# Attention nodes of a layer chain: sums of weights moved by transfers and divided untransposed

**Profile.** One profiled execution on the slowest core, in us unless ns is written; L12 is line 12 of the kernel. 1 busy time (PEld: TensorE's weight loads), 2 busy tenths in 40 slices (PEclk: granted clock), 3 DMA queues, 4 the chain that ended last, 5 costly groups with the idle time before them and its releaser, 6 DMA issues.

```text
span 3798.0 us, 76821 instructions
## 1 busy us (share of the span) xinstructions
PE 3505.4 (92%) x22284; PEld 1580.5 (42%) x22284; DVE 2880.3 (76%) x5857; ACT 2720.7 (72%) x4962; POOL 1429.4 (38%) x1236
## 2 busy tenths in 40 slices
PE   3898988989649999999999999999999999999997
PEld 2555555555424333333333333333333333333333
DVE  3656566566337888888788888878888888888884
ACT  1655555555416888888788888878888888888886
POOL 2333333333233333345433334543343444333432
PEclk9999999999857999999899999999999999999999
DMA  1000000000134443443334444443433444434331
GB/s 29 9 17 10 17 12 14 17 10 16 32 49 60 61 68 60 62 73 66 68 61 68 60 62 73 69 69 60 66 61 61 73 74 68 65 60 64 60 61 35
DMA packets 165189, 191.85 MB, mean 51 GB/s; under 512 B 34672, under 2 KB 89200, under 8 KB 164736
## 3 DMA queue, kind: packets, MB, share of 16 engines
q1 hardware_dynamic: 150784, 184.45, 29.6%
q10 hardware_dynamic: 13952, 1.87, 0.3%
HBM read 23.66 MB, written 8.44 MB: 8 GB/s over the span
## 4 chain that ended last, share of the span: by engine, by line
PE 60%; DVE 4%; ACT 3%; issue 3%; POOL 1%; DMA 0%; ACTq 0%; DVEq 0%; SPq 0%; POOLq 0%
PE b_ps L1473 23%; PE b_ps L1502 18%; PE b_ps L1455 5%; PE b_ps L1546 3%; DVE b_mx L1258 3%; PE b_ps L1554 2%; PE b_ps L1540 2%; PE b_ps L1526 2%; PE b_ps L1533 2%; ACT b_nrows L1394 1%; ACT b_prob L1362 1%; PE b_ps L1510 1%; PE b_ps L1487 1%; ACT b_xi L1341 1%; DVE b_nm L1266 0%
## 5 line engine op out<-in xcount | busy, mean ns | idle before, releaser
L1258 DVE TENSOR_REDUCE b_mx<-b_ps 128x1 f32<-128x512 f32 x3072 | 1956.3, 684 | 341.2 <-PE b_ps L1473 316.2
L1362 ACT ACTIVATE b_prob<-b_ps 128x512 f32<-128x512 f32 x3072 | 1661.5, 595 | 310.4 <-PE b_ps L1487 300.9
L1473 PE MATMUL b_ps<-b_kst,b_qst 48*128 48x512 f32 x3072 | 1152.4, 455 | 39.8 <-DVE b_mx L1258 25.7
L1487 PE MATMUL b_ps<-b_qst,b_kst 50*128 50x512 f32 x3072 | 1150.5, 451 | 2.6 <-ACT b_prob L1362 2.6
L1473 PEld LDWEIGHTS b_ps<-b_kst,b_qst 48*128 48x128 f32 x3072 | 474.0, 188 | 910.6 <-DVE b_mx L1258 722.9
L1502 PE MATMUL b_ps<-b_prob,b_vaug 128*32 128x512 f32 x6144 | 829.3, 612 | 0.0
L1169 POOL TENSOR_TENSOR b_qp<-b_qf,b_splitter 128x512 f32<-128x512 f32 x96 | 100.0, 1041 | 1079.8 <-ACT b_qf L1378 1079.8
L1487 PEld LDWEIGHTS b_ps<-b_qst,b_kst 50*128 50x128 f32 x3072 | 476.5, 186 | 20.3 <-ACT b_prob L1362 14.3
L555 DVE TENSOR_TENSOR a_hidden<-a_ps,a_dec 128x512 f32<-128x512 f32 x256 | 174.8, 690 | 237.1 <-PE a_ps L753 136.1
L633 ACT ACTIVATE a_absd<-a_ps 128x512 f32<-128x512 f32 x256 | 152.5, 596 | 225.4 <-PE a_ps L742 203.7
L1502 PEld LDWEIGHTS b_ps<-b_prob,b_vaug 128*32 128x32 f32 x6144 | 121.3, 108 | 270.9 <-issue 178.8
(11 more groups left out here) (215 smaller groups left out, 4748.1 us busy)
## 6 DMA issues: line engine op xcount, KB each, us to landing
b_kst<-b_kp SPq DMA_DIRECT2D x576, 128.0 KB, 4.4
b_qst<-b_qp SPq DMA_DIRECT2D x576, 128.0 KB, 4.3
a_x<-in_x SPq DMA_DIRECT2D x16, 256.0 KB, 3.0
x_mid<-a_xn SPq DMA_DIRECT2D x16, 256.0 KB, 2.3
b_xi<-x_mid SPq DMA_DIRECT2D x16, 256.0 KB, 2.8
b_xo<-x_mid SPq DMA_DIRECT2D x16, 256.0 KB, 2.7
out<-b_hx SPq DMA_DIRECT2D x16, 256.0 KB, 2.3
a_modb<-mod_rows SPq DMA_DIRECT2D x16, 192.0 KB, 3.4
```

The source lines that it names most:

```text
L1258: ve.tensor_reduce(mx[s % 2][:, k // CH, k % CH:k % CH + 1], s1_bank[(PAIRS * s + k) % SRING], AX.X, ALU.max).then_inc(max_done.sem, 1)
L1362: ac.activation(prob[n % PRING][:, k % 4, :], s2_bank[(PAIRS * s + k) % SRING], ACT.Exp).then_inc(exp_done.sem, 1)
L1473: pe.matmul(s1_bank[(PAIRS * s + k) % SRING], qst[s % RING][rows, h % 4, c * P:(c + 1) * P].bitcast(FP32R), kst[s % RING][rows, h % 4, :]. ...
L1487: pe.matmul(s2_bank[(PAIRS * s + k) % SRING], kst[s % RING][rows, j, c * P:(c + 1) * P].bitcast(FP32R), qst[s % RING][rows, j, :].bitcast( ...
```

**Old kernel.**

| what | value |
|---|---|
| time, median of 3 runs | 3802.77 us (3788.79 to 3803.64) |
| profiled execution: own time, span | 3799.78 us, 3798.0 us |
| busy over the span: PE, VectorE, ScalarE, GpSimd | 92%, 76%, 72%, 38% |
| granted TensorE clock, mean | 0.963 of full |
| transfers that stack the split keys and queries: number, size, issue to landing | 576 + 576, 128 KB each, 4.4 and 4.3 us |

**Reference program.**

```python
def _mha(q, k, v, wq, wk, wv, wo):
    B, S, d = q.shape
    dh = d // H
    qh = (q @ wq).reshape(B, S, H, dh)
    kh = (k @ wk).reshape(B, S, H, dh)
    vh = (v @ wv).reshape(B, S, H, dh)
    scores = jnp.einsum('bqhd,bkhd->bhqk', qh, kh) / jnp.sqrt(jnp.asarray(dh, q.dtype))
    attn = jax.nn.softmax(scores, axis=-1)
    ctx = jnp.einsum('bhqk,bkhd->bqhd', attn, vh).reshape(B, S, d)
    return ctx @ wo
...
for c in range(NUM_NOD):
    ...
    q = ew[c, 0] * (nodes[in_q] @ We[eq] + be[eq])
    k = ew[c, 1] * (nodes[in_k] @ We[ek] + be[ek])
    v = ew[c, 2] * (nodes[in_v] @ We[ev] + be[ev])
    o = _mha(q, k, v, Wq[c], Wk[c], Wv[c], Wo[c])
    nodes[c] = act_w[c] * o + q
```

**Change tried.** The values of the two groups of four heads now share one block of ones between them, so the second group's sums come out in the 16 partitions below its context rather than above. The context stays as the product leaves it, with channels on partitions. Twelve transfers in each slot bring the sums of weights into one 128 x 512 tile (each sum sixteen times, once for each channel) and the two halves of the context into another. VectorE then takes the reciprocal of the whole tile of sums and multiplies, in one step in half-step 6. The three sets of transposes and ScalarE's copy are gone. The weights are reordered once, at the start, to match.

```diff
--- before.py
+++ after.py
@@ -850,7 +850,7 @@
         wkv = sb("wkv", [P, 2, NODES, D])
         wo = sb("wo", [P, NODES, D])
         edge_q = sb("wq", [P, NODES, D])
-        wkd = sb("wkd", [P, NODES, D])
+        wkd, wvd = sb("wkd", [P, NODES, D]), sb("wvd", [P, NODES, D])
         bv = sb("bv", [P, NODES])
         ps = ctx.enter_context(nc.psum_tensor("w_ps", [P, 8, 512], FP32))
         loaded = ctx.enter_context(nc.semaphore("w_loaded"))
@@ -858,7 +858,7 @@
         M = Steps(sem[0], ["turned", "joined", "biases", "bo"])
         V = Steps(sem[1], ["ordered", "turned", "joined", "biases", "wo", "bo"])
         block = ctx.enter_context(nc.Block())
-        ALL = 16 * (8 + 3 * NODES)
+        ALL = 16 * (7 + MH + 3 * NODES)
 
         def load(eng, dst, src):
             eng.dma_start(dst, src, allow_slow_non_contiguous=True).then_inc(loaded, 16)
@@ -869,7 +869,9 @@
             for c, (edges, _) in enumerate(WIRING):
                 load(sync, edge[:, 0, c, :], a["We"][edges[1]])
                 load(sync, edge[:, 1, c, :], a["We"][edges[2]])
-            load(sync, wo[:], a["Wo"].rearrange("c m n -> m c n"))
+            for g in range(MG):
+                for j in range(4):
+                    load(sync, wo[32 * j + DH * g:32 * j + DH * (g + 1)], a["Wo"].rearrange("c m n -> m c n")[64 * g + DH * j:64 * g + DH * (j + 1)])
             M.start(sync)
             V.start(sync)
             sync.wait_ge(loaded, ALL)
@@ -895,7 +897,7 @@
                     ins = pe.transpose(ps[:, n // 4, (n % 4) * P:(n % 4 + 1) * P], edge[:, k, c, :], ident[:])
             ins.then_inc(M.sig(0, "turned"), 1)
             pe.wait_ge(V.sem[0], V.at("turned", 0))
-            heads = [wkd[:], wkv[:, 1]]
+            heads = [wkd[:], wvd[:]]
             for k in range(2):
                 for c in range(NODES):
                     n = k * NODES + c
@@ -916,7 +918,8 @@
             ve.wait_ge(loaded, ALL)
             for c in range(NODES):
                 for dst, src in ((w["wq"], edge_q), (wkd, wkv[:, 0])):
-                    ins = ve.tensor_copy(dst[:, c, :].rearrange("p (g d j) -> p g d j", g=MG, j=4), src[:, c, :].rearrange("p (g j d) -> p g d j", g=MG, j=4))
+                    ve.tensor_copy(dst[:, c, :].rearrange("p (g d j) -> p g d j", g=MG, j=4), src[:, c, :].rearrange("p (g j d) -> p g d j", g=MG, j=4))
+                ins = ve.tensor_copy(wvd[:, c, :].rearrange("p (j g d) -> p g j d", g=MG, j=4), wkv[:, 1, c, :].rearrange("p (g j d) -> p g j d", g=MG, j=4))
             ins.then_inc(V.sig(0, "ordered"), 1)
             ve.wait_ge(M.sem[0], M.at("turned", 0))
             ve.tensor_copy(edgeT[:].rearrange("p k c n -> p (k c n)"), ps[:, 0:3, :].rearrange("p a n -> p (a n)")).then_inc(V.sig(0, "turned"), 1)
@@ -988,15 +991,14 @@
         qf, kf = sb("qf", [P, T]), sb("kf", [P, T])
         qp, kp = ([sb(f"{n}{i}", [P, 2, T]) for i in range(2)] for n in ("qp", "kp"))
         qst, kst = ([sb(f"{n}{i}", [P, 4, T]) for i in range(RING)] for n in ("qst", "kst"))
-        vaug = [sb(f"vaug{i}", [P, CH, MH, 2 * DH]) for i in range(RING)]
+        vaug = [sb(f"vaug{i}", [P, CH, 4, 3 * DH]) for i in range(RING)]
         mx = [sb(f"mx{i}", [P, MH, CH]) for i in range(2)]
         nm = [sb(f"nm{g}", [P, CH, 2, 4], BF16) for g in range(MG)]
         nrows = sb("nrows", [64, T])
         nrow = [nrows[32 * g:32 * g + 8, :] for g in range(MG)]
         prob = [sb(f"prob{i}", [P, 4, T]) for i in range(PRING)]
         ctxu = [sb(f"ctxu{g}", [P, T]) for g in range(MG)]
-        rden = sb("rden", [P, CH, 4, 1])
-        ctxn, ctxT = sb("ctxn", [P, CH, D]), sb("ctxT", [P, T])
+        dens, ctxn = sb("dens", [P, T]), sb("ctxn", [P, T])
         ps = ctx.enter_context(nc.psum_tensor("b_ps", [P, 8, T], FP32))
         s1_bank = [ps[:, n, :] for n in range(SRING)]
         s2_bank = [ps[:, SRING + n, :] for n in range(SRING)]
@@ -1027,8 +1029,8 @@
 
         UNITS = MG * CH
         s2_done, exp_done, pv_done = count("s2_done", PAIRS), count("exp_done", PAIRS, ahead=2 * SLOTS), count("pv_done", UNITS)
-        ctx_out, ctx_turned, den_inv, ctx_norm = (count(n, MG) for n in ("ctx_out", "ctx_turned", "den_inv", "ctx_norm"))
-        ctx_back, ctxT_ready, o_raw, node_ready = (count(n, 1) for n in ("ctx_back", "ctxT_ready", "o_raw", "node_ready"))
+        ctx_out, den_moved, ctx_moved = count("ctx_out", MG), count("den_moved", 4, by=16), count("ctx_moved", 8, by=16)
+        den_inv, ctx_norm, o_raw, node_ready = (count(n, 1) for n in ("den_inv", "ctx_norm", "o_raw", "node_ready"))
         N_CONST = 16 * 3
         block = ctx.enter_context(nc.Block())
 
@@ -1097,6 +1099,20 @@
                 row = GROUP_ROWS * g + SROWS
                 sync.dma_start(qst[s % RING][row:row + 2], nrow[g]).then_inc(max_stacked[g].sem, 16)
 
+            def move_dens(it, s):
+                sync.wait_ge(ctx_out.sem, ctx_out.at(it, s, 0))
+                for j in range(4):
+                    sync.dma_start(dens[32 * j:32 * j + DH, :], ctxu[0][32 * j + DH:32 * j + 2 * DH, :]).then_inc(den_moved.sem, 16)
+
+            def move_context(it, s):
+                sync.wait_ge(ctx_out.sem, ctx_out.at(it, s, 1))
+                low, high = ([slice(32 * j + DH * i, 32 * j + DH * (i + 1)) for j in range(4)] for i in range(2))
+                for j in range(4):
+                    sync.dma_start(dens[high[j], :], ctxu[1][low[j], :]).then_inc(ctx_moved.sem, 16)
+                sync.wait_ge(den_moved.sem, den_moved.at(it, s, 3))
+                for j in range(4):
+                    sync.dma_start(ctxu[0][high[j], :], ctxu[1][high[j], :]).then_inc(ctx_moved.sem, 16)
+
             def load(it, n):
                 b = sync.snap(it * LANES + n) if n >= LANES or not isinstance(it, int) else n
 
@@ -1120,12 +1136,16 @@
                     load(it, LANES + t - INPUT)
                 if valid(t + 2):
                     stack(it, t + 2, qp, Q_PART, q_split, qst, q_stacked)
+                if ended(t, valid):
+                    move_context(it, t - 1)
                 if valid(t + 1):
                     store_max(it, t + 1, 0)
                 if ended(t, valid, 2) and last_node(t - 2):
                     store(it, lane(t - 2))
                 if valid(t + 3):
                     stack(it, t + 3, kp, K_PART, k_split, kst, k_stacked)
+                if valid(t):
+                    move_dens(it, t)
                 if valid(t + 1):
                     store_max(it, t + 1, 1)
                 if ended(t, valid) and last_node(t - 1):
@@ -1267,16 +1287,12 @@
                 ve.wait_ge(max_split.sem, max_split.at(it, s, 2 * g))
                 ve.scalar_tensor_tensor(nm[g][:, :, 1, :], m, -1.0, nm[g][:, :, 0, :], ALU.mult, ALU.subtract).then_inc(max_split.sem, 1)
 
-            def normalise(it, s, g):
-                ve.wait_ge(ctx_turned.sem, ctx_turned.at(it, s, g))
-                turned = misc.rearrange("p (c h w) -> p (c h) w", c=CH, h=4)
-                ve.reciprocal(rden[:].rearrange("p c h w -> p (c h) w"), turned[:, :, DH:DH + 1]).then_inc(den_inv.sem, 1)
-                ve.wait_ge(den_inv.sem, den_inv.at(it, s, g))
-                if g == 0:
-                    ve.wait_ge(ctx_back.sem, ctx_back.at(it, s - 1))
-                ve.tensor_tensor(ctxn[:, :, 64 * g:64 * g + 64].rearrange("p c (h d) -> p c h d", h=4),
-                                 misc.rearrange("p (c h w) -> p c h w", c=CH, h=4)[:, :, :, 0:DH],
-                                 rden[:].broadcast_to([P, CH, 4, DH]), ALU.mult).then_inc(ctx_norm.sem, 1)
+            def normalise(it, s):
+                ve.wait_ge(ctx_moved.sem, ctx_moved.at(it, s, 7))
+                ve.reciprocal(dens[:], dens[:]).then_inc(den_inv.sem, 1)
+                ve.wait_ge(den_inv.sem, den_inv.at(it, s))
+                ve.wait_ge(o_raw.sem, o_raw.at(it, s - 1))
+                ve.tensor_tensor(ctxn[:], ctxu[0][:], dens[:], ALU.mult).then_inc(ctx_norm.sem, 1)
 
             def finish_node(it, s):
                 ve.wait_ge(o_raw.sem, o_raw.at(it, s))
@@ -1311,10 +1327,8 @@
                             input_sums(it, LANES + t - INPUT)
                         if hs == 5:
                             input_shift(it, LANES + t - INPUT)
-                    if hs == 2 and ended(t, valid):
-                        normalise(it, t - 1, 0)
-                    if hs == 4 and ended(t, valid):
-                        normalise(it, t - 1, 1)
+                    if hs == 6 and ended(t, valid):
+                        normalise(it, t - 1)
                     if hs == 8 and ended(t, valid):
                         finish_node(it, t - 1)
                     if ended(t, valid) and last_node(t - 1):
@@ -1380,7 +1394,8 @@
             def values(it, s):
                 ac.wait_ge(v_raw.sem, v_raw.at(it, s))
                 ac.wait_ge(pv_done.sem, pv_done.at(it, s - RING, UNITS - 1))
```

(34 more changed lines are left out.)

**Estimate beforehand.** TensorE was taken as the limit: 26.9 us a slot less 2.0 of transposes, plus 3.2 for waiting on VectorE, gives 28.1, 1.0 more; over 96 slots 96 us, so 3900 us, range 3825 to 3985.

**After the run.** The kernel now needs 17.0% more time.

The changed kernel takes 4450.85 us (median of 4 runs, 4438.95 to 4454.70) against 3803.2 us before: a ratio of 1.170, 95% interval 1.1654 to 1.1746. It is 648 us slower, 6.75 us in each of the 96 slots.

The account below looks back on a forecast made before the run.

Parts of the forecast that it names:

- The cost of the reciprocal: On VectorE, a reciprocal of 512 elements per partition was put at 3.35 us, its product at about 0.7 us.
- What the piece does to TensorE: VectorE's unbroken 4.05 us between maxima outlasts TensorE's three-tile lead, covering about 2 us; TensorE then waits some 3 us.
- The 2.0 us of transposes are all on the path that sets the end: Node chain, TensorE the limit: removing the transposes takes 2.0 us off TensorE in each slot, all on the end-setting path.
- the best case, 3610 us: If VectorE's reciprocal costs about 0.7 us, the whole 2.0 us a slot is gained: 3610 us; chance of faster 0.09.
- The transfers should land before half-step 6: Transfers in each slot were expected to land before half-step 6; if late, they add to the wait, no size given.
- The sum: Per slot, TensorE's 24.9 us plus 3.2 us makes 28.1 us, 1.0 us more; 96 slots make 96 us.

**Why the prediction was right in direction and wrong in size.**

The prediction was 3900 us (3825 to 3985) against 3803 before; measured were 4450.85 us, slower by 648 us where about 100 had been forecast. The main cause of the loss is the reciprocal over a whole 128x512 tile: with it replaced by a plain pass the kernel took 4015.74 instead of 4450.85 us, 435 us less, and the same reciprocal and product added alone to the unchanged kernel cost 568 us (4362.50 against 3794.49).

- **The cost of the reciprocal: right.** From 253 ns for 16 elements per partition and 353 ns for 32, 3.35 us had been worked out for 512; 3.352 us were measured, and 0.692 us for the product (0.7 forecast). The Trainium skill ("VectorE: DVE Perf Modes", "First, the fixed hardware budget") says that the reciprocal runs as an iterative divide. The trace is in keeping with that: 3352 ns against 692 ns for a product of the same shape.
- **What the piece does to TensorE: the right mechanism, too small.** A wait of some 3 us was forecast. In one slot of the trace TensorE went on for 1.2 us after the reciprocal had begun, where about 2 us had been put down, and then waited 3.58 us in front of a score tile; over a long stretch it was idle 5.3 us a slot, the waits for late transfers among them. The wait is only a part of the price: the granted clock fell from 1.00 to 0.50 in the wait and stayed there for about 4 us of work, so that the projection after it took 2.07 us instead of 1.12, and over 1.5 us in every one of the 96 slots. The prediction had no term for the clock at all. At least a part of its share is shown by a run in which three useless products filled the wait: the kernel did more and took 4237.19 us, 214 us less. With wait and clock together the reciprocal cost 435 / 96 = 4.5 us a slot over a plain pass, more than its own 3.35 us. The Trainium skill ("TensorE: Matmul & The Clock Gate", "HAM oscillation — how this bites in real kernels") describes a loop that pays the clock's fall anew in each of its tiles; the trace agrees, with a fall in each slot.
- **"The 2.0 us of transposes are all on the path that sets the end": wrong.** TensorE was 99% busy before, and that was read as if every microsecond taken off it would come back. With transfers and division left out, so that little but the loss of the transposes remained, a plain slot took 26.5 us against 26.3 before, and the kernel 3874.90 us against 3794.49. Where the transposes had stood TensorE needed 2.90 us between two products of weights and values. Without them the step took 2.78 us, in which TensorE worked 2.47 us and waited 0.31 us for a maximum, while VectorE worked 2.41 us and waited 0.37 us for a score tile (the medians of the two waits over the 96 slots are the same). The two engines had nearly the same work there and, with three tiles between them, waited for each other in turn. Over a whole slot VectorE seemed to have 13% of slack, but before the change it was busy 11.77 of the 12.49 us of those half-steps. So almost nothing came back. No run gave TensorE a longer lead than three tiles, so this reading rests on the trace. The forecast of the best case, 3610 us, rested on the same step and was out of reach: with a plain pass in the reciprocal's place, and without the transfers as well, the kernel took 3874.90 us.
- **"The transfers should land before half-step 6": wrong.** The twelve moves are issued on the queue that also stacks queries and keys, and each issue held it about 0.63 us. In the slot followed in the trace the eight moves of the context stood behind six such issues that had waited for GpSimd, and took 5.1 us to issue themselves. VectorE waited 1.1 us a slot for them; leaving them out gave back 146 us with the reciprocal and 141 us without. The prediction put no number on this. The 4.4 us from issue to landing that the profile before shows say nothing of the order and the occupancy of the queue.
- **The sum.** A slot of 24.9 + 3.2 = 28.1 us had been forecast, and 33.9 us is the mean measured. Of the 5.8 us between them about 3.0, the largest part, lie in the transposes that gave nothing (27.9 us is the mean slot with division and transfers left out, the 1.1 us of the plain pass and product included, and 24.9 had been put down), 1.5 in the transfers (141 / 96), and 1.3 in the reciprocal, which cost 4.5 us where 3.2 had been put down for it and its product.

The reciprocal cut into four pieces of 128 columns took 4101.75 us where one piece took 4304.59 (transfers left out in both), with slightly more work on VectorE. So about half of the reciprocal's price came from its standing in one piece; the other half was left when it was cut. In one slot of that run the steps with the pieces took 3.19, 4.00 and 4.51 us, against 2.78, 2.98 and 3.99 us without a reciprocal; VectorE had no pause in the first two, and TensorE waited 0.7 to 0.9 us in each. How much of that half is again the clock, which still fell in part of the slots, wasn't separated. An order of issues with the context's moves ahead of the queries' wasn't tried. What share of the 435 us is the clock's isn't settled beyond the 214 us that the filled wait gave back, as the three products may hide a part of it.

**What to carry to other kernels.**

Before taking work off an engine that is 99% busy, look at the few microseconds where that work stands and ask how much room the next engine has there; the average over the stage hides it. Compare the longest uninterrupted piece of work that is moved to another engine with the depth of the buffers between the engines; here cutting it in four took back about half of its price. A wait of TensorE is paid twice when its clock falls. A transfer's time is not only its flight: count the issues ahead of it on its queue, and what those wait for.

**What the hardware showed that was not expected.**

Each issue of a transfer between two SBUF tiles held the SP queue about 0.63 us in the slot followed above, for 32 KB as for 128 KB (2.49 us for four, 3.80 us for six). A kernel became 214 us faster by three more matrix products in each slot, since these kept the granted clock up (0.944 of full against 0.877).
